# A graph network on one core: the carry ahead of the second batch's selections, the fold and the first batch's sums earlier on TensorE

**Trace summary.** The page is one execution under the profiler, slowest core; times in us unless marked ns, Lnnn a source line. Parts: engine busy times, 40 slices in busy tenths (PEclk is TensorE's granted clock), DMA queues, the critical chain, the costliest instruction groups (busy, mean ns, idle before and its releaser), DMA issues.

```text
span 4795.1 us, 118196 instructions
## 1 busy us (share of the span) xinstructions
PE 4357.7 (91%) x39995; PEld 3887.6 (81%) x39995; DVE 3522.3 (73%) x5807; ACT 1930.2 (40%) x4489; POOL 3522.2 (73%) x3635
## 2 busy tenths in 40 slices
PE   7899889779999979999989999998999997999997
PEld 6788888668888868888868888887888886888886
DVE  7666665468888768878867787876888776877776
ACT  3444444434444434444433444443444443434443
POOL 5777777667777767777767777776777776777775
PEclk8999999889999989999989999998999998999998
DMA  4344444334444434444433444433444443444443
GB/s 106 103 111 106 111 106 105 98 83 107 114 109 114 109 75 113 110 113 107 114 83 105 109 107 112 111 105 82 107 114 109 115 108 77 110 108 115 107 108 81
DMA packets 341890, 501.52 MB, mean 105 GB/s; under 512 B 136890, under 2 KB 291292, under 8 KB 341864
## 3 DMA queue, kind: packets, MB, share of 16 engines
q1 hardware_dynamic: 189566, 436.55, 31.1%
q0 software_dynamic: 115904, 59.57, 8.6%
q10 hardware_dynamic: 36394, 5.07, 0.6%
HBM read 438.76 MB, written 62.13 MB: 104 GB/s over the span
## 4 chain that ended last, share of the span: by engine, by line
PE 62%; POOL 14%; DVE 11%; issue 9%; DMA 2%; ACT 1%; DVEq 0%; POOLq 0%; ACTq 0%
PE g_ps L1202 27%; POOL xg L484 14%; PE eh_ps L1186 9%; PE slot_bank L1236 8%; PE cand_ps L1186 8%; PE slot_bank L1219 6%; DVE xm L878 5%; DVE kept L896 2%; PE slot_bank L1246 2%; PE cand_ps L1126 2%; DMA xg<-node_table,idx_now 1%; DVE carry L913 1%; PE slot_bank L1239 1%; DVE carried L912 1%; DVE sum_t L914 1%
## 5 line engine op out<-in xcount | busy, mean ns | idle before, releaser
L484 POOL DMA_INDIRECT xg<-node_table,idx_now x3472 | 3373.4, 972 | 1176.1 <-issue 1127.3
L1202 PE MATMUL g_ps<-xm,eh 128*128 128x224 f32 x9672 | 2216.1, 367 | 113.0 <-DVE xm L878 112.4
L1202 PEld LDWEIGHTS g_ps<-xm,eh 128*128 128x128 f32 x9672 | 1765.3, 193 | 260.0 <-issue 144.2
L625 ACT COPY g_sb<-g_ps 128x448 f32<-128x448 f32 (+1 forms) x2604 | 1346.1, 524 | 1527.6 <-PE g_ps L1202 1526.4
L878 DVE TENSOR_TENSOR xm<-xg,mask_bank 128x1344 f32<-128x1344 f32 x744 | 1240.1, 1667 | 289.5 <-DMA xg<-node_table,idx_now 263.9
L1186 PE MATMUL cand_ps<-h_parts,pick 128*128 128x416 f32 (+1 forms) x2976 | 777.8, 384 | 11.1 <-DVE pick L855 11.1
L896 DVE TENSOR_TENSOR kept<-cand_ps,chunk_mask 128x416 f32<-128x416 f32 x744 | 435.6, 589 | 425.8 <-PE cand_ps L1186 390.0
L901 DVE TENSOR_REDUCE xg<-kept 128x64 f32<-128x832 f32 x682 | 695.8, 1020 | 23.3
L896 DVE TENSOR_TENSOR kept<-eh_ps,chunk_mask 128x416 f32<-128x416 f32 x620 | 353.1, 589 | 338.3 <-PE eh_ps L1186 314.8
L1186 PE MATMUL eh_ps<-h_parts,pick 128*128 128x416 f32 (+1 forms) x2480 | 560.0, 368 | 22.8 <-DVE h_parts L844 22.8
L1186 PEld LDWEIGHTS cand_ps<-h_parts,pick 128*128 128x128 f32 x2976 | 553.1, 191 | 17.9 <-DVE h_parts L844 11.2
(11 more groups left out here) (142 smaller groups left out, 1882.8 us busy)
## 6 DMA issues: line engine op xcount, KB each, us to landing
eh<-eh_rows SPq DMA_DIRECT2D x311, 832.0 KB
lo_now<-lo_rows SPq DMA_DIRECT2D x374, 256.0 KB
xg<-node_table,idx_now POOLq DMA_INDIRECT x3472
eh_rows<-eh SPq DMA_DIRECT2D x63, 832.0 KB, 4.0
attr<-attr_t SPq DMA_DIRECT2D x63, 214.5 KB
slot_rows<-slot_sb ACTq DMA_DIRECT2D x186, 22.8 KB
node_table<-mh SPq DMA_DIRECT2D x42, 64.0 KB
agg<-slot_rows,row_idx POOLq DMA_INDIRECT x150, 2.4
```

The source lines that it names most:

```text
L484: pool.indirect_dma_start(xg[u][:, t, :], None, table, bass.IndirectOffsetOnAxis(ap=idx_now[u][:, t:t + 1], axis=0))\
L625: nc.scalar.copy(g_sb[:, :, t:t + k, :], g_ps[q % G_BANKS][:, 0:k * TC].rearrange("k (t i r) -> k i t r", i=D, r=SLOTS))\
L1202: last = nc.tensor.matmul(g_ps[q % G_BANKS][:, (t % 2) * TC:(t % 2 + 1) * TC], eh[u][:, t * K:(t + 1) * K], xm[u][:, t, :, :].rearrange("p ...
```

**Old kernel.**

- median of 3 runs: 4799.63 us (4799.42 to 4805.0)
- profiled execution: 4796.88 us, span 4795.1 us
- granted TensorE clock, mean: 0.961
- TensorE products busy: 4357.7 us, 91%
- VectorE busy: 3522.3 us, 73%
- GpSimd busy: 3522.2 us, 73%
- ScalarE busy: 1930.2 us, 40%
- gathers of rows (L484), 3472: 3373.4 us busy, 1176.1 us idle before them, of which issue 1127.3
- fold (L1246), 744 products: 93.9 us busy, 186.9 us idle before them, all until VectorE's sum_t (L914)

**Task.**

```
h = out = relu(relu(layernorm(x)) @ lin0_w.T + lin0_b)
eh = relu(edge_attr @ en1_w.T + en1_b)              # 103125 x 128
w_e = (eh @ en2_w.T + en2_b).reshape(-1, 32, 32)
for _ in range(6):
    msg = einsum('ei,eio->eo', out[src], w_e)
    agg = segment_sum(msg, dst, 3125) + conv_bias
    h = out = gru_cell(relu(agg), h)
return x + out
```

**Change tried.** VectorE calls `part_c` at the start of its part for u = 1, ahead of the first selection, not behind the first spread. TensorE calls `fold` behind the fourth group of products of u = 0 (before: behind the sixth), and `x_sums` of u = 0 behind the fifth group (before: behind the seventh and the last fetch). ScalarE's copies follow the same order. No instruction is added, removed or resized. The first step's functions change in the same way.

```
 ScalarE, turn:
                     xs_copy(n, u)
                     g_out(n, u, 3)
-                    g_out(n, u, 4)
-                    if u == 1:
-                        xs_out(n, u)
-                        stage_mask(u, j * 2 + u + 2)
-                    g_out(n, u, 5)
                     if u == 0 and follows:
                         slots_out(m - 1, j - 1)
+                    g_out(n, u, 4)
+                    xs_out(n, u)
+                    stage_mask(u, j * 2 + u + 2)
+                    g_out(n, u, 5)
                     g_out(n, u, 6)
-                    if u == 0:
-                        xs_out(n, u)
-                        stage_mask(u, j * 2 + u + 2)
                 sum_out(m)
 VectorE, turn:
                     dve.wait_ge(staged, n + 1)
+                    if u == 1 and follows:
+                        part_c(s, j - 1)
                     if not first:
                         select(n, u, 0, first)
                     wait_gathered(m, u, 0, first)
                     spread(u, 0)
-                    if u == 1 and follows:
-                        part_c(s, j - 1)
                     select(n, u, 2, first)
 TensorE, turn:
                     g_unit(n, u, 3)
+                    if u == 0 and follows:
+                        fold(m - 1)
                     g_unit(n, u, 4)
-                    if u == 1:
-                        x_sums(n, u, m)
+                    x_sums(n, u, m)
                     if goes_on:
                         fetch(n + 1, v, 2, False)
                     g_unit(n, u, 5)
-                    if u == 0 and follows:
-                        fold(m - 1)
                     g_unit(n, u, 6)
                     if goes_on:
                         fetch(n + 1, v, 3, False)
-                    if u == 0:
-                        x_sums(n, u, m)
                 slot_sums(s * BATCHES + j * 2, m)
```

More of the change, by code:

```diff
@@ L661, in first_turn @@
                     g_out(n, u, 3)
+                    if u == 0 and follows:
+                        slots_out(j - 1, j - 1)
                     relu(n + 1, 1 - u, (2,))
                     g_out(n, u, 4)
-                    if u == 1:
-                        xs_out(n, u)
-                        stage_mask(u, n + 2)
+                    xs_out(n, u)
+                    stage_mask(u, n + 2)
                     g_out(n, u, 5)
-                    if u == 0 and follows:
-                        slots_out(j - 1, j - 1)
                     relu(n + 1, 1 - u, (3,))
                     g_out(n, u, 6)
-                    if u == 0:
-                        xs_out(n, u)
-                        stage_mask(u, n + 2)
                 sum_out(j)
@@ L1267, in first_turn @@
                     g_unit(n, u, 3)
+                    if u == 0 and follows:
+                        fold(j - 1)
                     edge_network(n + 1, v, (2,))
                     g_unit(n, u, 4)
-                    if u == 1:
-                        x_sums(n, u, j)
+                    x_sums(n, u, j)
                     g_unit(n, u, 5)
-                    if u == 0 and follows:
-                        fold(j - 1)
                     edge_network(n + 1, v, (3,))
                     g_unit(n, u, 6)
-                    if u == 0:
-                        x_sums(n, u, j)
                     if goes_on:
```

**Predicted.** GpSimd's 18 gathers a turn were taken to bound the kernel, so each of five steps wins only 2 to 3.5 us, about 13 us together: 4799.6 - 13 = 4786.6 us, predicted as 4787 us, range 4776 to 4798.

**Outcome.** New time over old: 0.9921, so faster.

The changed kernel takes 4762.5 us (4760.41 to 4765.44), the kernel before 4799.52 us (4795.53 to 4806.17), medians of six runs each. The ratio is 0.9921, 95% interval 0.9909 to 0.9934: 37 us, or 0.8%, faster.

The account below looks back on a forecast made before the run.

Parts of the forecast that it names:

- the wait of 1.08 us a turn: TensorE's standstill before the fold in the last five steps' 155 turns, because VectorE does the carry only after selection and spread.
- the carry fits into VectorE's idle time: VectorE, before the second batch's first selection: idle 1.72 us, enough for the carry's 0.34 + 0.34 + 0.20 + 0.15 us.
- GpSimd then holds the turn: Last five steps: turns keep the pace of GpSimd's gathers, though TensorE alone could finish one in about 21.9 us.
- 18 x 1.245 + 0.5 = 22.9 us: GpSimd's turn: 18 gathers of 0.94 us plus 0.30 us issue, two stretched by about 0.25 us; all of 22.96 us.
- no wait of GpSimd would shorten: Inside a step, GpSimd was said to have no wait that a faster TensorE would shorten.
- a lead won once in a step, 2 to 3.5 us: TensorE catches up with the gathers once a step, not once a turn: 2 to 3.5 us, five steps about 13 us.
- the gather at 2417.96: Taken for a batch's sixth; lands some 2.4 us later, spread starts at 2424.37: lead about 4 us, 3 where landing is delayed.
- The strongest way to the other side: TensorE waits for ScalarE's copies 0.1 us a turn more than the fold gave back: 16 us slower, 4815 us; slower 0.05.

**Why the prediction was wrong, point by point.**

The change made the kernel 37 us faster (4799.5 to 4762.5 us, ratio 0.9921); 13 us were forecast, with a range that ended at 4776 us.

The main cause of the gain: VectorE's carry no longer keeps TensorE waiting at the fold, so TensorE's loop no longer sets the turn of 22.96 us, and GpSimd's gathers do. With the carry's move put alone into the kernel before, it took 4763.4 us, the whole gain; the wait at the fold over the last five steps was 7.0 us, where it had been 170.4. The fold's and the sums' new places, without the carry's, made it 5698 us.

*That the wait of 1.08 us a turn goes, and that the carry fits into VectorE's idle time.* Right in the main: over the last five steps the wait fell from 170.4 to 54.1 us. In a turn of the third step after the change the fold follows without a wait, and VectorE's 1.72 us of idle time are down to 0.23 us, with the carry in their place.

*That GpSimd then holds the turn, so that most of 1.08 us x 155 turns = 167 us isn't won.* Right. The spreads' wait for gathers over the last five steps went from 49.6 to 237.0 us, and those steps became only 29 us shorter.

*That GpSimd's 18 x 1.245 + 0.5 = 22.9 us were all of the turn before, and that no wait of GpSimd would shorten.* This step failed. The 0.5 us, two gathers stretched by VectorE's picks, were taken for a fixed cost. They were slack in disguise: GpSimd could have finished its turn up to half a microsecond sooner than TensorE, and the stretches took that up. The pick is VectorE's comparison for the one-hot matrices. Written so that it puts out a sum as well, it leaves the gathers alone: the kernel before then had gathers 62.7 us shorter in the last five steps, pauses 64.3 us longer, and turns of 22.96 us as before, but for the first few of a step, at 22.5. So GpSimd's floor was 18 x 1.25 = 22.5 us, not 22.9. One sign was there to be read: in part of the fourth step the stretches were smaller and GpSimd paused 0.46 us, not 0.30, once a turn, at the same 22.96 us.

*That the gain is a lead won once in a step, 2 to 3.5 us.* Wrong place. Most is won turn by turn: the last five steps became 29.2 us shorter, 25.3 of them between a step's first gather and its first gather of node sums, 0.16 us a turn, and 3.8 at the steps' ends, where 13 were forecast. The lead was misread too: the gather at 2417.96, taken for the sixth of its batch, is the fifth, counted from the step's start. The sixth starts at 2419.21, so with 2.4 us to land the lead was 2.8 us, not 4. What is left of the 37 us lies ahead of the last five steps, and half of it, in the profiled pair, ahead of the first gather, where the change has nothing.

*Why 0.16 us a turn and not 0.5.* GpSimd now sets the pace, and the picks, which follow the gathers' landing, strike them at changing moments. They lengthen a gather's mean by less than before (962 ns, against 969), and what they still add is now lost time. With the pick that also puts out a sum, and leaves the gathers at 947 ns, the changed kernel took 4713.3 us, 49 us less; the last five steps gave back the 42 us that the gathers lost. With the pick as a comparison of two tensors, which holds them longer (1015 ns), it took 4930.3 us, slower than the kernel before.

*The strongest way to the other side, TensorE waiting for ScalarE's copies in the new order.* It doesn't show in the time: with and without the new order it is 4762.5 and 4763.4 us.

On the picks the Trainium skill, page "SBUF — State Buffer", section "Who interferes with whom", says that VectorE and GpSimd share a pair of ports, that a one-input VectorE operation in a fast mode takes it, as does one with two inputs in SBUF against a GpSimd operation that reads there, and that a form that writes out its accumulator doesn't enter that mode. The three picks agree with this: 0.75 us with a scalar stretched gathers to 1.19 us, 1.22 us with two tensors stretched one to 1.93 us, and 1.27 us with an accumulator left them at 946 ns. The same section of the Trainium skill infers that an operation with two tensors leaves the making of DMA descriptors alone; here it held GpSimd's gathers all the same.

**What to carry to other kernels.**

An engine without visible pauses isn't for that the one that sets the pace: look whether its instructions are longer at some places than at others, and whether the chain of waits passes through it (here 1.2% of it before). Two engines with the same period to 0.01 us, one of which has room, may be locked through a shared resource, and then the stretch isn't a cost until the other engine gets faster. When a wait on one engine is removed, reckon the next engine's floor from its undisturbed instructions, and the gain from what disturbs them once it sets the pace.

**What the runs showed of the hardware that was not expected.**

The slower VectorE instruction can be the better one. A pick of 1.27 us that also writes a sum, with 0.08 us more to read it, took 49 us off the changed kernel against the pick of 0.75 us, because the gathers on GpSimd were left alone.

The stretch depends on the moment. A pick that started 0.32 us into a gather lengthened it by 0.24 us. In the changed kernel, picks that started 0.52 to 0.7 us into one left it at 0.944 us, took 0.77 to 0.94 us themselves, and made the next gather up to 0.10 us longer. The kernel before settled on moments at which GpSimd's turn equals TensorE's: of the 310 picks of its last five steps 259 lengthened a gather by 0.20 to 0.28 us, two a turn, which fills the 0.5 us of slack. With the pick of 1.22 us 227 did, by the same amount, though at another moment of the gather. In the changed kernel, where that slack is gone, the picks fall on all moments, and 24 did. How the two engines come to settle there is argued from these counts and not tested by itself.
